# A graph layer on one core: one gathered tile in four halves fetched row by row from two other engines, and a new order of VectorE's work at the end of a half

### What does this kernel compute?

```python
h = relu(layernorm(x))                       # x: 3125 nodes x 96, float32
e = relu(edge_attr_17 @ W1.T + b1)           # 103125 edges x 17 -> 96
w = e @ W2.T + b2
msg = w * h[src]                             # one row of h for each edge
agg = segment_sum(msg, dst, 3125)            # edges are sorted by dst
out = x + relu(h @ Ws.T + bs + agg @ Wn.T + bn)
```

### Which lines change?

From unit 3 on, in each pair of units, the first tile of the last block of the second half of the first unit (tile 12 of 16) is no longer gathered by GpSimd. Its 128 node numbers are loaded into one partition, read into registers by SyncE (72 of them) and ScalarE (56, four in each of 14 turns), and each row is fetched by a DMA of its own into `row_sb`. One more DMA carries the tile from there to `gathered` at the beginning of the next pair. The last tile of all is fetched in the same way, so that 12 tiles go this way. The loops of SyncE, ScalarE and VectorE now run over pairs of units. In VectorE's fourth turn of a half, four of the selections come ahead of the message, and `attr_r` (the remainder of the attributes) moves behind the selections.

```diff
+PAIR = 2
+ROW_SLOTS = [(0, 8), (8, 20), (20, 28), (28, 40), (40, 48), (48, 64), (64, 72)]
+ROW_TURNS = {2 + i: (72 + 4 * i, 76 + 4 * i) for i in range(PAIR * UNIT - 2)}
+ROW_J = HTILES - PMAX - 1
+ROW_LAST = TILES - 1 - UNITS * UNIT * BLOCK
+ROW_TILES = [(2 * u + 1) * HTILES + ROW_J for u in range(3, UNITS, PAIR)] + [TILES - 1]
...
+        def row_numbers(engine, part):
+            return nc.values_load_multi_w_load_instructions(
+                row_idx[0:1, part[0]:part[1]], engines=[engine], min_val=0, max_val=N - 1,
+                skip_runtime_bounds_check_because="node numbers of the edge list are below N")[1]
+
+        def row_gathers(eng, part, rows):
+
+            for p, r in zip(range(*part), rows):
+                eng.dma_start(row_sb[p:p + 1, :], h_dram[bass.ds(r, 1), :]).then_inc(rows_in, 16)
...
+            def deliver(v, k, j):
+
+                u = PAIR * v + 1
+                sp.wait_ge(rows_in, 16 * TILE * v)
+                sp.nop(nofuse=True)
+                sp.wait_ge(msg_done, HALF * (2 * u + k - 1))
+                sp.nop(nofuse=True)
+                sp.dma_start(g_sb[k][:, j, :], row_sb[:, :]).then_inc(row_copied, 16)
...
-            with sp.Fori(1, UNITS - 1) as u:
+
+            def pair(v):
+                u = unit_of((v, 0))
                 transpose(u, 1)
-                load_half(u + 1, 0)
+                if not known(v):
+                    deliver(v, 1, ROW_J)
+                sp.dma_start(row_idx[:, :], row_src[:, bass.ds(TILE * v, TILE)]).then_inc(row_idx_in, 16)
+                load_half(u + 1, 0, (v, 0), (None, ROW_SLOTS[0]), first=v)
                 transpose(u + 1, 0)
-                load_half(u + 1, 1)
-            transpose(UNITS - 1, 1)
...
-            with pool.Fori(1, UNITS) as u:
+            with pool.Fori(1, 1 + PAIR) as u:
                 gather(u, 0, HTILES - PEG[0])
                 gather(u, 1, HTILES - PEG[1])
-            gather(UNITS, 0, TILES - UNITS * UNIT * BLOCK)
+            with pool.Fori(1 + PAIR, UNITS, PAIR) as u:
+                gather(u, 0, HTILES - PEG[0])
+                gather(u, 1, HTILES - PEG[1] - 1)
+                gather(u + 1, 0, HTILES - PEG[0])
+                gather(u + 1, 1, HTILES - PEG[1])
+            gather(UNITS, 0, TILES - UNITS * UNIT * BLOCK - 1)
...
+                if part is not None:
+                    rows = row_numbers(mybir.EngineType.Activation, part)
                 if early:
                     node_evacuate(2 * s)
                 relu(u, s)
...
+                if part is not None:
+                    row_gathers(act, part, rows)
...
+                if q == HALF - 1 and more:
+                    picks(nu, nk, q, 0)
                 if before:
-                    message(pu, ps)
+                    message(pu, ps, pos)
...
-                if q == 3 and more:
-                    attr_r(u + 1, k)
                 if before:
                     one_hot(pu, ps)
-                if more:
+                if q < HALF - 1 and more:
                     picks(nu, nk, q, 0)
                 if adds:
                     at = window(qu, qs)
                 if more:
                     picks(nu, nk, q, 1)
+                if q == HALF - 1 and more:
+                    attr_r(u + 1, k)
```

More of the change, by code:

```diff
@@ L45 @@
 PICKS_LATE = 3
+PAIR = 2
[4 more added lines that the diff above has]
+ROW_TILES = [(2 * u + 1) * HTILES + ROW_J for u in range(3, UNITS, PAIR)] + [TILES - 1]
+assert UNITS % PAIR == 1 and max(b for _, b in ROW_TURNS.values()) == TILE and HTILES - PMAX - ROW_J == 1
 def peg_before(u, k):
@@ L78, in peg_reuse, with gnn_layer @@
     return next(d for d in range(1, at) if order[at - d] == order[at])
-def gnn_layer(nc, x, src, src_rows, dst, attr, attr_rows, w1, w1_part, b1, w2, ws, wn, out):
+def gnn_layer(nc, x, src, src_rows, row_src, dst, attr, attr_rows, w1, w1_part, b1, w2, ws, wn, out):
     fp32, bf16, fp16, i32 = (mybir.dt.float32, mybir.dt.bfloat16, mybir.dt.float16, mybir.dt.int32)
@@ L157, in gnn_layer @@
         stackT = [sb(f"stackT{k}", [KP, HTILES, TILE], bf16) for k in range(2)]
+        row_idx = sb("row_idx", [1, TILE], i32)
+        row_sb = sb("row_sb", [P, D])
         g_sb = [sb(f"gathered{k}", [P, HTILES, D]) for k in range(2)]
@@ L197, in gnn_layer @@
         gathered = [sem(f"gathered_in{s}") for s in range(UNIT)]
+        row_idx_in, rows_in, row_copied = sem("row_idx_in"), sem("rows_in"), sem("row_copied")
         l1_done, relu_done, l2_done, msg_done = (
@@ L227, in landed, with unit_of, last_slot, rows_free @@
             if known(u) and u == UNITS:
-                each_last = max(0, min(BLOCK, TILES - (UNITS * UNIT + s) * BLOCK))
+                each_last = max(0, min(BLOCK, TILES - 1 - (UNITS * UNIT + s) * BLOCK))
                 return 16 * (first + each * (UNITS - 1) + each_last)
             return 16 * first + 16 * each * u
+        def unit_of(at):
+            return PAIR * at[0] + 1 + at[1]
+        def last_slot(eng, at):
+            v, a = at
+            if a == 0 and not known(v):
+                eng.wait_ge(row_copied, 16 * v)
+            else:
+                eng.wait_ge(gathered[UNIT - 1], 16 * v + 16 * (2 + a))
+        def rows_free(eng, v):
+            eng.wait_ge(row_idx_in, 16 * v + 16)
+            eng.nop(nofuse=True)
+            if known(v):
+                eng.wait_ge(h_out, 32 * len(CHUNKS))
+            else:
+                eng.wait_ge(row_copied, 16 * v)
+            eng.nop(nofuse=True)
+        def row_numbers(engine, part):
[5 more added lines that the diff above has]
+                eng.dma_start(row_sb[p:p + 1, :], h_dram[bass.ds(r, 1), :]).then_inc(rows_in, 16)
         def flag_on(eng):
@@ L263, in load_attr, with load_half @@
                 sp.dma_start(nat[k][:, :, :], attr[h]).then_inc(nat_in[k], 16)
-            def load_half(u, k):
+            def load_half(u, k, at=None, parts=(None, None), first=None):
                 h = 2 * u + k
@@ L273, in load_half @@
                                  .broadcast_to([NP, PICKS])).then_inc(srcb_in[k], 16)
+                if parts[0] is not None:
+                    row_gathers(sp, parts[0], row_numbers(mybir.EngineType.SP, parts[0]))
                 for q in range(HALF):
-                    wait_count(sp, gathered[HALF * k + q], landed(u - 1, HALF * k + q))
+                    if at is not None and HALF * k + q == UNIT - 1:
+                        last_slot(sp, at)
+                    else:
+                        wait_count(sp, gathered[HALF * k + q], landed(u - 1, HALF * k + q))
                     sp.nop(nofuse=True)
                 sp.dma_start(idx_sb[k][:, :], src[h]).then_inc(idx_in[k], 16)
+                if first is not None:
+                    rows_free(sp, first)
+                if parts[1] is not None:
+                    row_gathers(sp, parts[1], row_numbers(mybir.EngineType.SP, parts[1]))
+            def deliver(v, k, j):
[5 more added lines that the diff above has]
+                sp.dma_start(g_sb[k][:, j, :], row_sb[:, :]).then_inc(row_copied, 16)
             def transpose(u, k):
@@ L304, in _ @@
                 load_half(1, k)
-            with sp.Fori(1, UNITS - 1) as u:
+            def pair(v):
+                u = unit_of((v, 0))
                 transpose(u, 1)
-                load_half(u + 1, 0)
+                if not known(v):
+                    deliver(v, 1, ROW_J)
+                sp.dma_start(row_idx[:, :], row_src[:, bass.ds(TILE * v, TILE)]).then_inc(row_idx_in, 16)
+                load_half(u + 1, 0, (v, 0), (None, ROW_SLOTS[0]), first=v)
                 transpose(u + 1, 0)
-                load_half(u + 1, 1)
-            transpose(UNITS - 1, 1)
-            load_half(UNITS, 0)
-            load_attr(UNITS, 1)
-            transpose(UNITS, 0)
+                load_half(u + 1, 1, (v, 0), ROW_SLOTS[1:3])
+                transpose(u + 1, 1)
+                load_half(u + 2, 0, (v, 1), ROW_SLOTS[3:5])
+                transpose(u + 2, 0)
+                load_half(u + 2, 1, (v, 1), ROW_SLOTS[5:7])
+            pair(0)
+            with sp.Fori(1, UNITS // PAIR) as v:
+                pair(v)
+            deliver(UNITS // PAIR, 0, ROW_LAST)
+            sp.wait_ge(srcb_in[1], 16 * (UNITS + 1))
+            sp.wait_ge(idx_in[1], 16 * (UNITS + 1))
             flag = flag_on(sp)
@@ L440, in node_evacuate, with turn @@
                        ps_g[i % 2][0:D, 0:n * NP].rearrange("p (c n) -> p c n", c=n)).then_inc(node_sb, 1)
-            def turn(u, s, last=False):
+            def turn(u, s, last=False, part=None):
                 k, q = s // HALF, s % HALF
                 early = known(u) and u == 0 and s < HALF
+                if part is not None:
+                    rows = row_numbers(mybir.EngineType.Activation, part)
                 if early:
@@ L474, in _, with pair @@
             act.wait_ge(own_rows, 1)
-            with act.Fori(1, UNITS) as u:
-                for s in range(UNIT):
-                    turn(u, s)
```

(41 more changed lines are left out.)

### Where does the old version spend its time?

One profiled execution on the slowest core, in us unless ns is written; L12 is line 12 of the kernel. 1 busy time (PEld: TensorE's weight loads), 2 busy tenths in 40 slices (PEclk: granted clock), 3 DMA queues, 4 the chain that ended last, 5 costly groups with the idle time before them and its releaser, 6 DMA issues.

```text
span 865.6 us, 23247 instructions
## 1 busy us (share of the span) xinstructions
PE 786.8 (91%) x7240; PEld 713.2 (82%) x7240; DVE 568.9 (66%) x2283; ACT 228.8 (26%) x355; POOL 643.8 (74%) x675
## 2 busy tenths in 40 slices
PE   0679999999999999999999999999999999999997
PEld 0568888888888888888888888888888888888886
DVE  7566666666666666666666666666666666666664
ACT  3622222222222222222222222222222222222221
POOL 4777777777777777777777777777777777777774
PEclk9999999999999999999999999999999999999998
DMA  7633543533443544443443453453353353354351
GB/s 200 116 77 79 110 91 81 114 86 81 103 97 81 103 97 83 96 103 81 95 107 81 89 110 81 84 116 81 81 118 83 81 113 85 81 112 89 81 109 31
DMA packets 156666, 81.96 MB, mean 95 GB/s; under 512 B 132326, under 2 KB 145232, under 8 KB 156654
## 3 DMA queue, kind: packets, MB, share of 16 engines
q1 hardware_dynamic: 132446, 48.24, 25.3%
q0 software_dynamic: 21088, 32.43, 18.8%
q10 hardware_dynamic: 3120, 1.15, 0.5%
HBM read 52.63 MB, written 2.40 MB: 64 GB/s over the span
## 4 chain that ended last, share of the span: by engine, by line
PE 64%; DVE 11%; POOL 10%; issue 10%; DVEq 3%; DMA 2%; ACT 1%; POOLq 0%; SPq 0%
PE ps_g L567 37%; PE ps_l L540 15%; POOL gathered L349 10%; PE ps_ag L552 7%; DVE pick L747 6%; PE ps_l L529 3%; DVEq L781 2%; DVE gathered L768 1%; DVE nat_r L720 1%; DMA stackT<-stack 1%; PE ps_l L521 1%; DMA x_sb<-x_in 0%; DVE msg L760 0%; DMA gathered<-h_rows,idx 0%; PE ps_l L519 0%
## 5 line engine op out<-in xcount | busy, mean ns | idle before, releaser
L349 POOL DMA_INDIRECT gathered<-h_rows,idx x659 | 635.0, 964 | 205.9 <-issue 200.2
L567 PE MATMUL ps_g<-h_part,pick 125*128 125x288 bf16 x3675 | 674.1, 286 | 39.3 <-DVE pick L747 39.3
L567 PEld LDWEIGHTS ps_g<-h_part,pick 125*128 125x128 bf16 x3675 | 354.6, 115 | 61.5 <-issue 46.9
L540 PE MATMUL ps_l<-w_sb,relu 97*128 97x96 f32 x1616 | 291.3, 264 | 0.0
L540 PEld LDWEIGHTS ps_l<-w_sb,relu 97*128 97x128 f32 x1616 | 267.1, 193 | 20.9
L747 DVE TENSOR_SCALAR pick<-srcx 125x384 bf16<-125x384 f16 x1250 | 264.6, 276 | 11.0 <-issue 10.4
L760 DVE TENSOR_TENSOR msg<-ps_l,gathered 128x384 f32<-128x384 f32 x202 | 112.3, 556 | 213.1 <-PE ps_l L540 206.5
L552 PEld LDWEIGHTS ps_ag<-hot,msg 128*96 128x96 f32 x1616 | 230.5, 165 | 25.2 <-DVE msg L760 2.8
L424 ACT ACTIVATE relu<-ps_l 96x512 f32<-96x512 f32 x202 | 119.7, 593 | 412.0 <-PE ps_l L529 410.7
L552 PE MATMUL ps_ag<-hot,msg 128*96 128x32 f32 x1616 | 225.2, 222 | 3.1 <-DVE aggT L788 2.9
L529 PE MATMUL ps_l<-stackT,w_s 122*96 122x512 bf16 x202 | 78.3, 388 | 5.9 <-DMA stackT<-stack 5.3
(11 more groups left out here) (71 smaller groups left out, 115.4 us busy)
## 6 DMA issues: line engine op xcount, KB each, us to landing
gathered<-h_rows,idx POOLq DMA_INDIRECT x659, 2.5
srcb<-src_rows SPq DMA_DIRECT2D x50, 187.5 KB
nat<-attr_half SPq DMA_DIRECT2D x52, 136.0 KB
out_rows<-fin_sb ACTq DMA_DIRECT2D x24, 46.9 KB
x_sb<-x_in SPq DMA_DIRECT2D x1, 1050.0 KB
idx<-src_half SPq DMA_DIRECT2D x51, 8.0 KB, 1.7
stackT<-stack SPq DMA_TRANSPOSE x51
x_sb<-x_in SPq DMA_DIRECT2D x2, 336.0 KB
```

The lines of the kernel that those rows point to most:

```text
L349: pool.indirect_dma_start(g_sb[k][:, j, :], None, h_dram[:, :], bass.IndirectOffsetOnAxis(ap=idx_sb[k][:, j:j + 1], axis=0)).then_inc(gath ...
L540: last = mm(ps_l2[s % 2][:, j * D:(j + 1) * D], r_sb[s % 2][:, j * TILE:(j + 1) * TILE], w2_sb[:, :], start=True, stop=True)
L567: last = mm(ps[:, 0:NPARTS * D], pick[k][:, c, at * TILE:(at + 1) * TILE], h_part[:, c].rearrange("p n f -> p (n f)"), start=(c == 0), sto ...
```

### How long did it take before?

| what | value |
|---|---|
| median of 3 runs | 867.66 us |
| the profiled execution's own time | 867.51 us |
| its span | 865.6 us |
| TensorE matmul busy | 786.8 us (91%) |
| GpSimd busy | 643.8 us (74%) |
| VectorE busy | 568.9 us (66%) |
| ScalarE busy | 228.8 us (26%) |
| first gather starts | 20.70 us |
| last gather starts | 855.27 us |
| granted TensorE clock, mean | 0.996 |

### Did it help?

Change in run time: +2.4%.

The changed kernel takes 889.32 us (median of 4 runs, 885.0 to 891.33) against 867.73 us. The ratio is 1.0242, with a 95% interval of 1.0201 to 1.0283. The profiled execution took 888.05 us, with a span of 886.2 us.

The account below looks back on a forecast made before the run. GpSimd was taken as the bound before and after: 12 gathers fewer at 1.264 us save 15.2 us, 867.7 - 15.2 = 852.5 us, forecast as 853.0 us, with TensorE following through VectorE's new order; range 849 to 859 us.

Parts of the forecast that it names:

- its way to slower: ScalarE's row issues exceed idle time, second-layer relu late, 12 x 14 turns 0.15 us longer: 25 us, some 878; slower 0.08.
- SyncE runs a half ahead: SyncE's queue: issues 72 of a pair's 128 small transfers and register loads, running a half ahead; no cost given.
- the full engine: GpSimd: 52 gathers a pair at 1.264 us make 65.7 us, the loop's own pace; TensorE has idle time, GpSimd none.
- The size of its relief: GpSimd: 12 gathers fewer at 1.264 us each save 15.2 us, giving 867.7 - 15.2 = 852.5 us.
- The step by which the new order gives TensorE time: VectorE: four selections before the message, remainder behind; last selection up to 1.2 us earlier, more than TensorE's 0.84 us wait.

### Why was the prediction wrong?

**The forecast was 853.0 us (849 to 859) and faster; 889.32 us was measured.** The main cause is a wait, not a cost of issue. ScalarE must wait, at the head of the third turn of a pair and ahead of that turn's relu, until the tile fetched for the pair before has been copied out of the one row buffer and the next row numbers are loaded. SyncE makes that copy only behind the last rows, a jump to the head of its loop that stalls 2.65 us, and a transpose of 2.86 us; then the copy takes 3.04 us to land. ScalarE sat idle for 10.59 us, TensorE for 3.29 us, and the granted clock fell to 0.74 and 0.83 in the two stretches of 4 us behind. This came back in ten pairs and cost TensorE 33.9 us of standstill. With ScalarE's part moved two turns later, all rows still fetched, the kernel stood at 1.0013 of before (0.999 to 1.0037), where the whole change stood at 1.0242. By the ratios that edit accounts for 2.3 of the 2.4%. Two other kernels that keep the wait, one with VectorE's old order and one with VectorE's loop of one unit, took 897.9 and 897.6 us beside the 877.4 us of this one, 20 us more. The size is less sure than the cause: the profiled spans with the wait and with it moved, taken against levels of the kernel before that were 8 us apart, differ by 12.3 us (886.2 and 873.9), 7.4 of them before the last gather starts and 4.9 behind it.

**The prediction named ScalarE as the danger, by the wrong mechanism.** That it looked at the right engine is partly luck. It compared four row issues in a turn with 2.0 us of idle time ahead of a relu and took them as hidden; its way to slower was the issues' own length. The issues and register loads do lead to some 31 us of short waits for relu when only the long wait is moved away, but that kernel stands at 1.0013, and GpSimd's idle time between gathers, 202.8 us, is that of the kernel without any rows, 202.2. The step that failed is the one that put SyncE's 72 rows and the copy at no cost because "SyncE runs a half ahead". It read SyncE's queue without the 72 issues, the longer loop and the new dependence of ScalarE on the queue's end; what it put at nothing measured 10.59 us of idle ScalarE and 3.29 us of TensorE in one pair.

**That GpSimd is the full engine, and sets the pace of the kernel before, was right.** With the new order of VectorE's work alone and all 659 gathers, TensorE's waits for selections fell from 39.3 to 11.5 us and the kernel did not get faster (ratio 1.0034, 1.0002 to 1.0065).

**The size of its relief was wrong.** The sum took 12 x 1.264 = 15.2 us from GpSimd and left the other 647 gathers at their old length. Without any row fetch, but with 12 gathers fewer and the new order, the kernel was at 1.0007 (0.999 to 1.0023): one gather took 990 ns, not 964, and 647 x 0.026 = 17 us is more than the 15.2. (The 964 ns belong to a profile of the kernel before at 867.5 us; it took 870.1 us beside this run, so some of the 17 us may be due to that.) With the old order in that kernel the gathers took 971 ns and the ratio was 0.9896, about 9 us of gain, and there TensorE's waits for selections (35.4 us) held the rest.

**The step by which the new order gives TensorE time, selections moved ahead of the message, overlooked what the selections do to GpSimd.** Gathers longer than 1.1 us fall together with selections. Between 100 and 850 us there are 5 of them before, 39 with the new order alone, 15 with the rows and the old order, 61 after the whole change, 52 without rows in the new order, 20 without rows in the old, and 2 when 24 of 25 selections are left out. In the changed kernel 328 gathers overlap a selection in their first 0.94 us, and 60 of these are long; of the 246 others one is. Before the change 342 overlap one and only 5 are long. That selections lengthen gathers is shown, and that the new order makes it happen oftener; why it does is not, as the number that overlap did not grow. The likely reason is their position in time against a gather every 1.25 us, and no run fixed that position. The Trainium skill, GPSIMD Engine Reference, section Key points, says that GpSimd shares its SBUF interfaces with VectorE and contends with instructions of VectorE in a two-port mode or with two inputs in SBUF. The trace fits that, though no row shows the mode of a selection: one gather beside six selections took 1.98 us, its neighbours 0.94.

**VectorE's longer loop was not in the prediction and was not the cause.** It stalls for up to 2.9 us at the loop's end, 27.4 us in ten times. With the loop of one unit back, 8.4 us were left and the ratio was still 1.0226 (1.0184 to 1.0269), since the wait for the row buffer remained.

**The end of the kernel was missed too.** The last gather starts at 866.22 us and the span ends at 886.2, 20 us later, against 10 before. The last tile's rows are fetched in SyncE's last slots and its copy is issued at 876.86 us, so GpSimd no longer sets the end. The wait is part of this: with ScalarE's rows two turns later the end took 15.1 us (858.8 to 873.9), and without ScalarE's rows and its wait 13 us (857.43 to 870.4).

Added up in ratios: 12 gathers fewer, -1.0%; the new order's longer gathers, +1.1%; the rows as such, between 0.1% (all of them, wait moved) and 0.5% (SyncE's alone); the wait for the row buffer, +2.3%. The kernel before stood at different levels beside these runs (867.7 to 875.5 us), so this sum is good to some tenths of a per cent at best.

### What carries over to other kernels?

Work given to an engine with idle time brings its waits along: a wait for a free buffer in front of that engine's critical instruction lasts until the slowest queue that empties the buffer is done, however idle the engine is. Follow that queue to its last entry, loop end included, or put the wait where nothing is due for some turns, or give the buffer a second copy. When an engine is full, allow for its instructions changing length once its neighbour's are moved: the gain is the old count times the old mean less the new count times the new mean, and here a mean that grew by 3% outweighs the 2% of the instructions saved.

### What did the runs show of the hardware?

- VectorE's loop over two units, and SyncE's loop over two units with its row issues, stall at their ends: 2.78 us on VectorE at 330.6 us and 2.65 us on SyncE (both listed as issue). The queue of instructions had 7 packets before, 118 after, 62 without row issues (VectorE's long loop remains) and 67 with VectorE's short loop (SyncE's remains), some 55 for each long loop, five in each of its 11 rounds. The Trainium skill, Runtime: NRT & Kernel Launch, section Instruction fetch mechanics, says that a taken branch to a target outside the small window of loaded instructions stalls until the page is fetched. The trace agrees: the packets and the stalls came with the long loops, and VectorE's stalls fell from 27.4 to 8.4 us with its short one.
- An indirect gather of 128 rows takes 0.94 us alone and up to 1.98 us beside a run of selections (fp16 to bf16, 125x384), but most that overlap selections (268 of 328 in the changed kernel) are not longer than 1.1 us.
- A row's issue takes 0.23 us on SyncE and 0.24 on ScalarE, and eight in a row with their register moves 3.17 us, 0.4 each. A load of four row numbers takes ScalarE 0.59 us, and one of 8 to 16 takes SyncE 0.78 us (medians).
- 3.3 us of standstill of TensorE were followed by a granted clock of 0.74 and 0.83 in the two windows of 4 us behind. Of ten standstills of 2.9 to 4.1 us eight were followed by such a fall, while two, of 3.0 and 3.4 us, had a clock of 1.00 in the 8 us behind them. Waits of at most 1.7 us left the mean at 0.995.
